# GRU sweeps on eight cores: reset and update gates of one more sweep in 16 bits, the subtraction on TensorE, and one sweep with an older reset gate

### What does this kernel compute?

```python
Xz = x @ Wxz.T + bxz;  Xr = x @ Wxr.T + bxr;  Xh = x @ Wxh.T + bxh
def step(H, xs):
    Z = sigmoid(xz + H @ Whz.T + bhz)
    R = sigmoid(xr + H @ Whr.T + bhr)
    H_tilda = tanh(xh + (R * H) @ Whh.T + bhh)
    return Z * H + (1.0 - Z) * H_tilda
...
x = x + (states @ Whq.T + bhq)
x = x + experts(x, cond)
```

### What was edited?

In sweep 8 the gates R and Z use the 16-bit states and weights; its candidate stays fp32. `in_full` holds R and Z only. ScalarE writes the high part of H's input from PSUM, TensorE subtracts it in the same bank with a negated identity, and ScalarE writes the rest; GpSimd only makes that identity, early. Sweep 2 computes no R: it uses the R that sweep 1 left in `r_round`. The pieces of the fp32 input work move to other items. Left out below are the declarations of the new tile and semaphores.

```diff
@@ -42,13 +42,18 @@
 FULL_ITEM = (1 + ROUND_SWEEPS) * B
+FULL_GATES_ITEM = FULL_ITEM + B
+OLD_RESET_SWEEP = 2
 TOLERANCE = 2.0 ** -16
...
-EXACT_CAND = {B + 2 * c: c for c in range(CHUNKS)}
-KEEP_CAND = {B + 3 + 2 * b: b for b in range(B)}
-EXACT_GATE = {2 * B + 2 * (gate * B + b): (gate, b) for gate in (R, Z) for b in range(B)}
-KEEP_GATE = {4 * B - 1 + 2 * (gate * B + b): (gate, b) for gate in (R, Z) for b in range(B)}
+GATE_PIECES = [(gate, b) for gate in (R, Z) for b in range(B)]
+EXACT_CAND = {4: 0, 6: 1}
+KEEP_HIGH = {6: 0, 8: 1}
+SUBTRACT_HIGH = {8: 0, 9: 1}
+KEEP_LOW = {9: 0, 11: 1}
+EXACT_GATE = dict(zip((10, 11, 12, 14, 18, 20, 22, 26), GATE_PIECES))
+KEEP_GATE = dict(zip((17, 19, 21, 25, 29, 31, 32, 33), GATE_PIECES))
@@ -107,7 +113,7 @@
-        in_full = sb("in_full", [P, GATES, N])
+        in_full = sb("in_full", [P, 2, N])
         in_high = sb("in_high", [P, N], F32R)
@@ -159,7 +165,8 @@
         gate_bank = [[banks[gate * CHUNKS + c][:, 0:CN] for c in range(CHUNKS)] for gate in range(GATES)]
-        exact_in = {R: banks[7], Z: banks[6], H: banks[6]}
+        exact_gate = {R: banks[6], Z: banks[7]}
+        exact_cand = [banks[6][:, 0:CN], banks[7][:, 0:CN]]
@@ -211,9 +218,21 @@
+        def next_full_gates(item):
+
+            return FULL_GATES_ITEM <= item + B < ITEMS
+
         def refills(item):
-            return (item - FULL_ITEM) // CB + 1
+            return (item - FULL_GATES_ITEM) // CB + 1
+
+        def keeps_reset(item):
+
+            return item // B == OLD_RESET_SWEEP
+
+        def r_swept(item):
+
+            return swept(item) - min(max(item + 1 - OLD_RESET_SWEEP * B, 0), B)
@@ -243,13 +262,16 @@
+        def gates_full(item):
+            return item >= FULL_GATES_ITEM
+
         def state_before(item):
-            return state_full if is_full(item) else state_round
+            return state_full if gates_full(item) else state_round
...
                 return state_end
-            return state_full if is_full(item + B) else state_round
+            return state_full if gates_full(item + B) else state_round
@@ -357,19 +379,26 @@
-                pe.matmul(tokens(exact_in[H], c), gate_cols(w_in_sb, H), tokens(x_sb, c), start=True, stop=True).then_inc(exact_cand_done, 1)
+                pe.matmul(exact_cand[c], gate_cols(w_in_sb, H), tokens(x_sb, c), start=True, stop=True).then_inc(exact_cand_done, 1)
+
+            def subtract_high(c):
+
+                pe.wait_ge(cand_high, c + 1)
+                if c == 0:
+                    pe.wait_ge(ident_rounded, 2)
+                add(exact_cand[c], ident_minus[:, :], tokens(in_high, c)).then_inc(cand_rest, 1)
...
-                if gate == Z and b == 0:
-                    pe.wait_ge(cand_kept, B)
-                pe.matmul(row_tokens(exact_in[gate], b), gate_cols(w_in_sb, gate), row_tokens(x_sb, b), start=True, stop=True).then_inc(exact_gate_done, 1)
+                if b == 0:
+                    pe.wait_ge(cand_low, 1 if gate == R else CHUNKS)
+                pe.matmul(row_tokens(exact_gate[gate], b), gate_cols(w_in_sb, gate), row_tokens(x_sb, b), start=True, stop=True).then_inc(exact_gate_done, 1)
...
-                if item + B >= FULL_ITEM:
+                if item + B >= FULL_GATES_ITEM or gate == R and keeps_reset(item):
                     return
-                pe.wait_ge(r_done if gate == R else z_done, swept(item) if gate == R else item + 1)
+                pe.wait_ge(r_done if gate == R else z_done, r_swept(item) if gate == R else item + 1)
                 seed(gate, chunk_of(item))
@@ -378,7 +407,6 @@
                 if full:
-                    pe.wait_ge(ident_rounded, 1)
                     pe.wait_ge(cand_low, chunk_of(item) + 1)
@@ -386,16 +414,16 @@
                 if opens_chunk(item):
-                    if is_full(item):
+                    if gates_full(item):
                         pe.wait_ge(r_seeded if gate == R else z_seeded, refills(item))
...
-                    pe.wait_ge(r_done if gate == R else z_done, swept(item - 1) if gate == R else item)
-                if gate == R:
+                    pe.wait_ge(r_done if gate == R else z_done, r_swept(item - 1) if gate == R else item)
+                if gate == R or keeps_reset(item):
                     pe.wait_ge(state_done, item - B + 1)
...
                     pe.wait_ge(w_rec_r_rounded if gate == R else w_rec_z_rounded, 1)
-                recur(gate, item % B, state_before(item)[:, item % B:item % B + 1, 0:T], is_full(item)).then_inc(r_pre if gate == R else z_pre, 1)
+                recur(gate, item % B, state_before(item)[:, item % B:item % B + 1, 0:T], gates_full(item)).then_inc(r_pre if gate == R else z_pre, 1)
@@ -419,7 +447,8 @@
                 if item < ITEMS:
-                    gate_of_item(R, item)
+                    if not keeps_reset(item):
+                        gate_of_item(R, item)
                     if closes_chunk(item - 1) and item > B:
@@ -427,6 +456,10 @@
                     seed_cand(item - 3, True)
+                if item in EXACT_CAND:
+                    exact_cand_input(EXACT_CAND[item])
+                if item in SUBTRACT_HIGH:
+                    subtract_high(SUBTRACT_HIGH[item])
                 if item in EXACT_GATE:
@@ -440,8 +473,6 @@
                     first_biases(1)
-                if item in EXACT_CAND:
-                    exact_cand_input(EXACT_CAND[item])
@@ -594,26 +625,28 @@
-                if closes_chunk(item) and next_full(item):
-
-                    act.wait_ge(r_done if gate == R else z_done, swept(item) if gate == R else item + 1)
-                    if item < FULL_ITEM:
+                if closes_chunk(item) and next_full_gates(item):
+
+                    act.wait_ge(r_done if gate == R else z_done, r_swept(item) if gate == R else item + 1)
+                    if item < FULL_GATES_ITEM:
                         act.wait_ge(gate_kept, gate * B + (chunk_of(item) + 1) * CB)
...
-            def keep_row(gate, b):
-                return act.activation(row_tokens(in_full[:, gate, :], b), row_tokens(exact_in[gate], b), ACT.Identity, bias=bias_of(gate))
-
-            def keep_cand(b):
-
-                act.wait_ge(exact_cand_done, CHUNKS)
-                keep_row(H, b).then_inc(cand_kept, 1)
+            def keep_high(c):
+
+                act.wait_ge(exact_cand_done, c + 1)
+                act.activation(tokens(in_high, c), exact_cand[c], ACT.Identity, bias=bias_of(H)).then_inc(cand_high, 1)
+
+            def keep_low(c):
+
+                act.wait_ge(cand_rest, c + 1)
+                act.activation(tokens(in_low, c), exact_cand[c], ACT.Identity, bias=bias_of(H)).then_inc(cand_low, 1)
...
                 act.wait_ge(exact_gate_done, (gate + 1) * B)
-                keep_row(gate, b).then_inc(gate_kept, 1)
+                act.activation(row_tokens(in_full[:, gate, :], b), row_tokens(exact_gate[gate], b), ACT.Identity, bias=bias_of(gate)).then_inc(gate_kept, 1)
@@ -629,10 +662,13 @@
                 if item < ITEMS:
-                    act.wait_ge(r_pre, swept(item))
-                    r_gate(item % B, r_of(item)).then_inc(r_done, 1)
-                    if item in KEEP_CAND:
-                        keep_cand(KEEP_CAND[item])
+                    if not keeps_reset(item):
+                        act.wait_ge(r_pre, r_swept(item))
+                        r_gate(item % B, r_of(item)).then_inc(r_done, 1)
+                    if item in KEEP_HIGH:
+                        keep_high(KEEP_HIGH[item])
+                    if item in KEEP_LOW:
+                        keep_low(KEEP_LOW[item])
                     if item in KEEP_GATE:
@@ -869,7 +905,7 @@
             def reset_of_item(item):
-                dve.wait_ge(r_done, swept(item))
+                dve.wait_ge(r_done, r_swept(item))
                 dve.wait_ge(state_done, item - B + 1)
@@ -921,6 +957,7 @@
             pool.tensor_copy(ident_round[:, :], ident_bf[:, :]).then_inc(ident_rounded, 1)
+            pool.tensor_scalar(ident_minus[:, :], ident_bf[:, :], -1.0, None, ALU.mult).then_inc(ident_rounded, 1)
@@ -931,12 +968,6 @@
             pool.tensor_copy(w_rec_round[:, H * P:], w_rec_sb[:, H * P:]).then_inc(w_rec_h_rounded, 1)
-
-            for c in range(CHUNKS):
-                pool.wait_ge(cand_kept, (c + 1) * CB)
-                pool.tensor_copy(tokens(in_high, c), tokens(in_full[:, H, :], c)).then_inc(cand_high, 1)
-                pool.wait_ge(cand_high, c + 1)
-                pool.tensor_tensor(tokens(in_low, c), tokens(in_full[:, H, :], c), tokens(in_high, c).bitcast(F32), ALU.subtract).then_inc(cand_low, 1)
```

More of the change, by code:

```diff
@@ L102, in gru_moe_program @@
         ident_round = sb("ident_round", [P, P], F32R)
+        ident_minus = sb("ident_minus", [P, P], F32R)
         ident_bf = sb("ident_bf", [P, P], BF16)
@@ L179, in gru_moe_program @@
```

(2 more changed lines are left out.)

### What does the profiler show before the change?

The page is one execution under the profiler, slowest core; times in us unless marked ns, Lnnn a source line. Parts: engine busy times, 40 slices in busy tenths (PEclk is TensorE's granted clock), DMA queues, the critical chain, the costliest instruction groups (busy, mean ns, idle before and its releaser), DMA issues.

```text
span 74.2 us, 1876 instructions; the slowest of 8 cores (72.9 to 74.2 us)
## 1 busy us (share of the span) xinstructions
PE 67.9 (91%) x558; PEld 56.7 (76%) x558; DVE 58.6 (79%) x236; ACT 53.7 (72%) x229; POOL 11.8 (16%) x23
## 2 busy tenths in 40 slices
PE   5989899797999988999999999999999999999910
PEld 5975687575876646999999999999968888568800
DVE  0044999999999999999989999999982699987220
ACT  0728799797999999999999999999713793520000
POOL 6049304262000000000000000000008930000000
PEclk9999999999999999999999999999999999999999
DMA  0654910000000000000000000000000000000030
GB/s 0 176 198 100 409 47 0 0 9 0 0 9 0 0 0 0 0 0 0 4 0 9 4 0 0 0 0 0 9 0 4 0 0 0 0 0 0 17 104 29
DMA packets 1198, 2.10 MB, mean 28 GB/s; under 512 B 268, under 2 KB 1060, under 8 KB 1188
## 3 DMA queue, kind: packets, MB, share of 16 engines
q1 hardware_dynamic: 900, 1.74, 7.0%
q10 hardware_dynamic: 288, 0.24, 1.0%
HBM read 1.71 MB, written 0.26 MB: 27 GB/s over the span
## 4 chain that ended last, share of the span: by engine, by line
PE 60%; DVE 19%; issue 9%; DMA 5%; ACT 2%; DVEq 0%; ACTq 0%
PE bank L299 38%; PE bank L450 10%; DVE state_round L712 7%; DVE reset_round L704 6%; DMA w_in_sb<-w_in 5%; PE bank L502 5%; DVE update L708 4%; PE bank L496 3%; PE bank L489 1%; PE bank L360 1%; PE bank L461 1%; DVE x L717 1%; ACT cand L581 1%; DVE out_sb L822 1%; DVE state_full L712 0%
## 5 line engine op out<-in xcount | busy, mean ns | idle before, releaser
L299 PE MATMUL bank<-state_full,w_rec_sb 128*128 128x128 f32 x112 | 18.8, 290 | 0.2 <-DVE state_full L712 0.2
L708 DVE SCALAR_TENSOR_TENSOR update<-z_gate,cand 128x128 f32<-128x128 f32 x60 | 16.8, 282 | 1.4 <-ACT cand L581 1.1
L593 ACT ACTIVATE cand<-bank 128x128 f32<-128x128 f32 x56 | 16.0, 286 | 1.1 <-PE bank L299 0.8
L590 ACT ACTIVATE z_gate<-bank 128x128 f32<-128x128 f32 x56 | 16.0, 285 | 0.0
L299 PEld LDWEIGHTS bank<-state_full,w_rec_sb 128*128 128x128 f32 x112 | 14.6, 190 | 0.9 <-ACT bank L603 0.3
L712 DVE TENSOR_TENSOR_SCAN state_round<-z_gate,update 128x129 f16<-128x129 f32 x28 | 12.9, 462 | 0.0
L299 PE MATMUL bank<-state_round,w_rec_round 128*128 128x128 f16 x56 | 11.8, 220 | 1.0 <-DVE state_round L712 1.0
L712 DVE TENSOR_TENSOR_SCAN state_full<-z_gate,update 128x129 f32<-128x129 f32 x28 | 11.8, 420 | 0.0
L299 PE MATMUL bank<-x_round,w_in_round 128*128 128x256 f16 x42 | 11.2, 285 | 0.3 <-ACT w_in_round L573 0.3
L299 PE MATMUL bank<-reset_full,w_rec_sb 128*128 128x128 f32 x56 | 11.0, 279 | 0.0
L603 ACT ACTIVATE bank<-in_full 128x256 f32<-128x256 f32 x28 | 10.9, 390 | 0.0
(11 more groups left out here) (93 smaller groups left out, 102.0 us busy)
## 6 DMA issues: line engine op xcount, KB each, us to landing
moe_w<-w_moe SPq DMA_DIRECT2D x1, 968.0 KB
x_sb<-x_t SPq DMA_DIRECT2D x2, 128.0 KB, 3.7
out_t<-out_sb SPq DMA_DIRECT2D x2, 128.0 KB, 3.2
w_in_sb<-w_in ACTq DMA_DIRECT2D x1, 195.0 KB, 3.9
w_rec_sb<-w_rec SPq DMA_DIRECT2D x1, 192.0 KB, 3.9
small_sb<-small ACTq DMA_DIRECT2D x1, 34.5 KB, 4.0
sel_sb<-selectors SPq DMA_DIRECT2D x1, 24.0 KB
```

The costliest lines, as they stand in the source:

```text
L299: return pe.matmul(dst, lhs, rhs, start=start, stop=stop, skip_group_check=True)
L590: return act.activation(z_gate[:, b:b + count, 1:SLOT], by_row(bank_of(Z, b, count)), ACT.Sigmoid)
L593: return act.activation(row_tokens(cand, b, count), bank_of(H, b, count), ACT.Tanh)
L708: return dve.scalar_tensor_tensor(out=update[:, b:b + count, 1:SLOT], in0=z_gate[:, b:b + count, 1:SLOT], scalar=1.0, in1=by_row(row_token ...
```

### What were the times without the change?

| what | value |
| --- | --- |
| time, median of 3 (lowest to highest) | 76.03 us (75.96 to 76.13) |
| the profiled execution's own time, and its span | 76.08 us, 74.2 us |
| spans of the 8 cores | 72.9 to 74.2 us |
| mean granted TensorE clock of the cores | 0.990 to 1.000 |
| busy over the span: PE, PEld, DVE, ACT, POOL | 91%, 76%, 79%, 72%, 16% |
| DVE reset product, 16-bit and fp32, mean of one | 217 ns, 289 ns |
| ACT refill of a bank from `in_full`, mean of one | 390 ns, 28 of them |

### Faster or slower?

The kernel now needs 2.6% less time.

The changed kernel takes 74.02 us (median of 4, 73.83 to 74.36) against 76.06 us before. The ratio is 0.9737 with a 95% interval of 0.9699 to 0.9775: 2.0 us or 2.6% faster. The forecast was 74.5 us, with a range of 74.0 to 75.2 us.

What follows compares the result with a forecast made beforehand. The prediction took VectorE to bound the 16-bit sweeps and TensorE and ScalarE the fp32 sweeps. It summed 76.03 - 1.05 (subtractions) - 0.45 (sweep 8's gates) = 74.53, said as 74.5 us, range 74.0 to 75.2 us.

Steps and rivals of the forecast that it cites:

- GpSimd's subtraction: 16-bit sweeps: two GpSimd subtractions stretch VectorE scans from 0.42 to 0.94 and 0.95 us; removing both gives 1.05 us.
- the idle moments of later sweeps: Before the fp32 sweeps: VectorE has no idle time in which the 1.05 us of the two scans would have been regained.
- What sets the pace in 16 bits: 16-bit sweeps: VectorE sets the pace; its scans take 0.42 us, but two take 0.94 and 0.95 us.
- Sweep 8's gates in 16 bits: Sweep 8: eight of twelve recurrent matmuls made 16-bit, four ScalarE refills gone; at best 0.67 us, taken as 0.45 us.
- VectorE's fp32 reset product: Sweep 8: it stays fp32, 289 instead of 217 ns four times, which takes 0.29 us back.
- two kept pieces: Sweep 8: two kept gate pieces now fall into it, counted against its gain without a size of their own.
- both TensorE and ScalarE for full in fp32: Fp32 sweeps: TensorE is busy 3.00 of 3.00 us, and ScalarE too.
- The old reset gate and the new places of the early work: Sweep 2: omitting R frees TensorE and ScalarE where VectorE is the limit; 0.1 us, set against the early fp32 input product.
- the fp32 input product ahead of an early candidate: Early work: the fp32 input product now stands ahead of an early candidate, a cost set against the omitted reset gate's 0.1 us.
- the two casts: GpSimd: the change takes both casts away along with both subtractions; no separate gain was given.
- The feared end: Final check: last two sweeps too far apart, exact loop of 128 turns runs, about 290 us; chance of slower 0.05.

### Why was the prediction right in its main step and too small in its sum?

**GpSimd's subtraction.** The prediction said that two GpSimd subtractions of 128 by 256 fp32 had lengthened two VectorE scans from 0.42 to 0.94 and 0.95 us, and that removing them would give 1.05 us. That is the main cause of the measured outcome. The second of the two, which the prediction named without its row, stands in the trace of before 0.12 us ahead of the second long scan (at 16.21):

```profile
16.09 0.79 POOL L939 TENSOR_TENSOR in_low<-in_full,in_high 128x256 fp32r<-128x256 f32 x1
```

With only the subtractions taken out of the kernel before, sweeps 1 to 3 took 8.97 instead of 9.97 us (1.00 us), and the kernel 0.9865 of before (0.9802 to 0.9928), 1.0 us less. With two subtractions that nobody needs put into the changed kernel, the same stretch grew by 1.04 us. VectorE did not win the time back in the idle moments of later sweeps either: sweeps 4 to 6 took the same with and without the long scans.

The Trainium skill bears on this ("SBUF — State Buffer", section "Who interferes with whom"): a VectorE instruction with two SBUF inputs and a GpSimd instruction that reads SBUF want the same read port, and whichever comes first keeps it for its whole instruction while the other stands still. The trace agrees on who waits: where the subtractions were put in, the product that started 0.03 us after one of them (13.38) ended 0.07 us after its end (14.15 against 14.08). It does not show a full stop for all of the recorded time. The product lost 0.55 us where 0.70 us of the subtraction were still to come, and the first long scan 0.52 of 0.66 us.

**What sets the pace in 16 bits.** The prediction said that VectorE does. Windows of core 7 of the kernel before, sweeps 1 to 3 and sweep 5 (columns as in the earlier trace rows):

```profile
9.60:12.79 3.19, 3.19 (x33) 2.56 (x32) 3.02 (x13) 2.98 (x16) 0.72 (x2) 1.00 0.03 8
12.79:16.21 3.42, 3.03 (x30) 2.25 (x29) 3.41 (x14) 2.98 (x15) 1.35 (x3) 1.00 0.01 5
16.21:19.57 3.36, 2.96 (x30) 2.19 (x29) 3.36 (x13) 2.90 (x15) 0.98 (x2) 1.00 0.00 0
22.42:25.22 2.80, 2.75 (x26) 1.66 (x24) 2.80 (x14) 2.80 (x15) 0.00 (x0) 1.00 0.00 0
```

That holds for sweeps 2 and 3, where the long scans stand. In sweep 1 it is TensorE that never rests (3.19 of 3.19 us, VectorE 3.02), and in sweep 5 ScalarE is as busy as VectorE. Once the subtractions were gone from the kernel before, TensorE was busy for all of sweeps 1 and 2 (3.20 and 2.93 us; VectorE 3.04 and 2.93).

**Sweep 8's gates in 16 bits.** The prediction gave 0.45 us: 0.67 us between an fp32 sweep (3.47 us) and a 16-bit one (2.80 us), less what VectorE's fp32 reset product and two kept pieces take. It priced the reset product alone at 0.29 us, which leaves 0.38 us or less, so its 0.45 us was a choice and not a sum. Measured: 0.51 us in the stretch where they act (3.47 to 2.96 us). With the gates put back to fp32 and the kept pieces at their old places that stretch took 3.47 us again, and with most pieces left at the new places 3.65 us: no placing that was tried gave the gain without the 16-bit gates. The prediction took both TensorE and ScalarE for full in fp32. In this stretch with fp32 gates ScalarE was busy 3.47 of 3.47 us and TensorE 3.26, and with the 16-bit gates ScalarE and VectorE were both busy 2.96 of 2.96 us; whether the eight matmuls or the four refills were worth more wasn't tried apart. The term was small by 0.06 us.

**The old reset gate and the new places of the early work.** This is the step that failed: the prediction took VectorE for the limit around sweep 2, gave the omitted R 0.1 us and set that against the fp32 input product ahead of an early candidate, net zero. Both turned out larger, and TensorE is what never rests there: in the changed kernel with sweep 2's own R computed, it was busy 3.46 of 3.46 us in sweep 1 and 2.92 of 2.92 in sweep 2, VectorE 2.96 and 2.82. Counted from the kernel before without subtractions (8.97 us in sweeps 1 to 3), the new way of splitting H's input and the new places, with the GpSimd casts gone, cost 0.31 us (9.28 us), and leaving R out of sweep 2 then gives 0.66 us (8.62 us). Net 0.35 us, where the prediction had nothing.

The omission is not worth 0.66 us by itself: in the kernel before without subtractions, which still has its casts and its old places, it moved the stretch by 0.04 us only (sweep 2 by 0.10 us, about what the prediction gave it). The prediction also named the two casts as removed and gave them no price. Without the subtractions they still lengthened two weighings by 0.12 and 0.09 us, so they can be up to 0.2 of the net 0.35 us; no run took them out alone.

**The sum.** 1.00 + 0.35 + 0.52 = 1.87 us, against a forecast of 1.50 and a measured 2.04 us (1.7 to 2.3 us by the interval). The mean span of the eight cores fell by the same 1.87 us; the 0.17 us left are within the spread of the times. The result lies 0.02 us above the lower end of the range: the range held by little, since the sum lacked the 0.35 us. The feared end, that the last two sweeps would lie too far apart and the exact loop would run, did not come: the time leaves no room for it.

### What carries over to other kernels?

Where VectorE sets the pace, look in its timeline for single instructions longer than their kind and lay GpSimd's timeline beside them. A GpSimd subtraction of 128 by 256 with two fp32 inputs cost VectorE 0.52 to 0.55 us here each time, although nobody may wait for its result. Work dropped from engines that seem idle enough should be priced from the window in which it runs, in the arrangement that it will meet: here the same omission was worth 0.66 us beside crowded TensorE work and 0.04 us elsewhere.

### What did the runs show of the hardware?

The collision has no favourite instruction: in one kernel a scan stretched (0.42 to 0.94 us), in another a 16-bit product (0.22 to 0.77 us), each the first VectorE instruction that began under a GpSimd subtraction of 0.72 to 0.79 us, and each with two inputs. A GpSimd cast with one fp32 input does it too, for a shorter time. With the subtractions left out of the kernel before, a weighing took 0.38 instead of 0.26 us, starting 0.37 us into a cast of 0.61 us. With sweep 2's R left out as well, a product took 0.43 instead of 0.22 us, starting 0.05 us into a cast of 0.40 us. The kernel before shows it ahead of its first long scan:

```profile
11.98 0.61 POOL L937 CAST in_high<-in_full 128x256 fp32r<-128x256 f32 x1 [4.00 <-ACT in_full L606]
12.36 0.38 DVE L708 SCALAR_TENSOR_TENSOR update<-z_gate,cand 128x128 f32<-128x128 f32 x1
```

What counts is how much of the GpSimd instruction is still to come when VectorE's starts. In these rows the loss was that time less 0.11 to 0.15 us: 0.52 of 0.66 us for the scan, 0.55 of 0.70 for the product, 0.21 of 0.35 for the product under a cast, 0.12 of 0.23 for the weighing above.

Where a scan had started just before the cast (11.48 against 11.49), the scan kept its 0.42 us, and the cast took 0.61 us; it took 0.40 us where only the tail of a weighing ran ahead of it. The Trainium skill ("SBUF — State Buffer", section "Who interferes with whom") has the same rule of order: the instruction that starts first keeps the port, and the other one waits. These rows agree with it.
